# Two early value projections instead of four, first weights on another queue, idle matmuls, and a new order on every engine

### What does this kernel compute?

```python
x = x + layernorm(attn(layernorm(x)))     # attention with RMS-normed q, k
x = x + layernorm(ffn(layernorm(x)))      # rotary attention, then experts

def attn(x):                              # 16 heads of 128
    q, k, v = x @ wq, x @ wk, x @ wv
    scores = rms_norm(q) @ rms_norm(k).T
    return softmax(scores) @ v @ wo

def ffn(x):
    a = layernorm(x)
    q, k, v = a @ wq + bq, a @ wk + bk, a @ wv + bv
    q, k = rotary(q), rotary(k)
    a = softmax(causal(q @ k.T / sqrt(128))) @ v @ wo + bo
    h = x + a
    return h + moe(layernorm(h))          # 4 experts, the 2 best of each token
```

### Which lines change?

The two first weight pieces are issued by ScalarE's queue (`load_first`) instead of behind both tiles of `x`, and tile 0 is loaded and normalised first. After the first transposes come seven more matmuls on zeros, and twelve such matmuls (`idle`, without a wait) stand around the transposes between the layers. Only units 4 and 5 have value projections in banks of their own; those of 6 and 7 go through `ps_proj`, in turn with the queries and keys, and `wait_ring` has each wait for the copy out of the bank's last content. The order of the loads, the split between ScalarE and VectorE, and the lists of all engines are new. No arithmetic of the result changes.

```diff
-LOADS = (0, 1, 2, 4, 5, 6, 3, 8, 9, 10, 7, 12, 13, 14, 11, 18, 22, 15, 26, 30, 16, 17, 20, 21, 24, 25, 19, 28, 29, 23, 27, 31, 32, 33, 34, 35)
+LOADS = (0, 1, 2, 4, 5, 6, 3, 8, 9, 10, 7, 12, 13, 14, 11, 15, 18, 16, 17, 22, 20, 21, 26, 24, 25, 19, 30, 28, 29, 23, 27, 31, 32, 33, 34, 35)
 SPLIT = tuple(p for p in LOADS if p < 4 * NU and (p % 4 < 3 or p // 4 < NG))
-HIGH_ACT = (1, 2, 4, 5, 6, 8, 10, 12, 14, 18, 15, 30, 17, 21, 25, 29)
-HIGH_DVE = (3, 9, 7, 13, 11, 22, 26, 16, 20, 24, 28)
-LOW_POOL = (6, 3, 8, 9, 10, 7, 12, 13, 14, 11, 18, 22, 15, 26, 30, 16, 17, 20, 21, 24, 25, 28, 29)
+HIGH_ACT = (1, 2, 4, 5, 6, 8, 10, 12, 14, 15, 16, 22, 21, 24, 30, 29)
+HIGH_DVE = (3, 9, 7, 13, 11, 18, 17, 20, 26, 25, 28)
+LOW_POOL = (6, 3, 8, 9, 10, 7, 12, 13, 14, 11, 15, 18, 16, 17, 22, 20, 21, 26, 24, 25, 30, 28, 29)
 LOW_DVE = (1, 2, 4, 5)
 TILED = (3, 7)
 WHOLE = tuple(U for U in range(NU) if U not in TILED)
+EARLY_V = (4, 5)
+PROJECTED = tuple((V, i) for V in range(NG, NU) for i in ((0, 1, 2, 3) if V in EARLY_V else (4, 5, 0, 1, 2, 3)))
...
-        ps_v = {0: [ps_tr[0], ps_tr[1], ps_o, ps_y], 1: [ps_s[0], ps_s[1], ps_tr[0], ps_tr[1]]}
+        ps_early_v = [ps_tr, ps_s]
...
-            return 6 * V + i + 1 if layer(V) == 0 else 6 * NG + 4 * (V - NG) + i + 1
+            return 6 * V + i + 1 if layer(V) == 0 else 6 * NG + PROJECTED.index((V, i)) + 1
...
+            load_x(0)
             load_x(1)
-            load_x(0)
-            load_first(1)
-            load_first(0)
+            load_small()
             load_pair(1)
-            load_small()
             load_pair(2)
             load_pair(4)
+            load_pair(6)
             load_pair(5)
-            load_pair(6)
             load_pair(3)
             load_pair(8)
+            load_pair(9)
+            load_pair(10)
+            load_pair(13)
...
+            load_first(0)
+            load_first(1)
             load_ident()
+            first_constants()
+            xT_high(0, 0)
             first_high(0)
-            xT_high(0, 0)
             first_high(1)
-            first_constants()
             xT_high(0, 1)
             split_high(1)
             square_sums(0, 0)
+            split_high(2)
             square_sums(0, 1)
-            split_high(2)
             square_sums(0, 2)
...
             set_zeros()
             tile_stats(0, 0)
+            tile_mean(0, 0)
             tile_stats(0, 1)
-            tile_mean(0, 0)
             tile_mean(0, 1)
             norm(0, 0)
             norm(0, 1)
+            xT_low(0, 0)
             first_low(0)
-            xT_low(0, 0)
             first_low(1)
...
             inverse_pair(3, 0, 0)
+            inverse_pair(3, 1, 0)
             normalise_pair(3, 0, 0)
-            split_high(26)
-            inverse_pair(3, 1, 0)
-            split_high(16)
             normalise_pair(3, 1, 0)
-            o_low(2, 1)
+            split_high(20)
             row_max_pair(3, 0, 1)
             row_max_pair(3, 1, 1)
...
             xT_first(1, 1)
-            split_high(20)
+            split_high(26)
             xT_low(1, 1)
-            norm_h0(1)
             rotate_a(4, 0)
             rotate_a(4, 1)
             rotate_a(4, 2)
+            rotate_a(4, 3)
             rotate_b(4, 0)
             rotate_b(4, 1)
             rotate_sum(4, 0)
             rotate_sum(4, 1)
-            split_high(24)
             rotate_b(4, 2)
             rotate_b(4, 3)
-            rotate_a(4, 3)
             rotate_sum(4, 2)
+            rotate_sum(4, 3)
+            split_high(25)
             row_max(4, 0)
...
+            def idle(n):
+
                 for _ in range(n):
                     pe.matmul(ps_tr[0][:, 0:P], zeros[:], zeros[:], start=True, stop=True)
 
...
             def project_v(V, t):
 
-                pe.wait_ge(xT_high_done[t], 2)
-                pe.wait_ge(*high_of(4 * V + 2))
-                if t == 0 and V < NG + 2:
-                    wait_head(pe, probsT_copied, NG - 1, last_head(NG - 1, V - NG))
-                elif t == 0 and V == NG + 2:
-                    wait_pair(pe, o_done, NG - 1, 0 if NG - 1 in TILED else 1)
-                elif t == 0:
-                    pe.wait_ge(y_saved, 1)
-                    wait_pair(pe, o_done, NG - 1, 1)
-                elif V < NG + 2:
-                    pe.wait_ge(xT_full_done[0], 2)
-                    pe.wait_ge(xT_full_done[1], 2)
-                else:
-                    pe.wait_ge(v2_copied[0], V - NG - 1)
-                rows_matmuls(ps_v[t][V - NG], 4 * V + 2, t, False, True).then_inc(v_proj_done[t], 1)
+                p = 4 * V + 2
+                pe.wait_ge(*high_of(p))
+                if V in EARLY_V:
+                    n = EARLY_V.index(V)
+                    pe.wait_ge(xT_high_done[t], 2)
+                    if t == 0:
+                        wait_head(pe, probsT_copied, NG - 1, last_head(NG - 1, n))
+                    else:
+                        pe.wait_ge(xT_full_done[0], 2)
+                    rows_matmuls(v_bank(V, t), p, t, False, True).then_inc(v_proj_done[t], 1)
+                else:
+                    wait_ring(V, 4 + t)
+                    rows_matmuls(v_bank(V, t), p, t).then_inc(proj_done, 1)
+
+            def wait_ring(V, i):
+
+                n = PROJECTED.index((V, i))
+                if n >= 2:
+                    U, j = PROJECTED[n - 2]
+                    pe.wait_ge(*((qk_biased, 4 * (U - NG) + j + 1) if j < 4 else (v2_copied[j - 4], U - NG + 1)))
...
-            keep_warm(11)
-            keep_warm(1)
+            keep_warm(12)
             transpose_x(0, 0)
             transpose_x(0, 1)
+            keep_warm(7)
...
+            idle(7)
             transpose_x(1, 0)
+            idle(5)
+            project_v(4, 0)
             transpose_x(1, 1)
-            project_v(4, 0)
+            project_v(5, 0)
             project_qk(4, 0)
-            project_v(4, 1)
             project_qk(4, 1)
             project_qk(4, 2)
             project_qk(4, 3)
-            project_v(5, 0)
+            project_v(4, 1)
             project_v(5, 1)
             project_qk(5, 0)
             project_qk(5, 1)
-            project_v(6, 0)
             scores(4, 0)
             scores(4, 1)
...
+            project_v(6, 0)
+            project_v(6, 1)
+            transpose_probs(4, 0)
             project_qk(6, 0)
             project_qk(6, 1)
-            scores(4, 2)
-            scores(4, 3)
-            project_v(7, 0)
-            project_v(7, 1)
+            transpose_probs(4, 1)
+            project_qk(6, 2)
+            project_qk(6, 3)
```

More of the change, by code:

```diff
@@ L257, in wait_used, with wait_projected @@
                 wait_out(engine, V)
-            elif kind == 2 and layer(V):
-                engine.wait_ge(v_proj_done[1], V - NG + 1)
+            elif kind == 2 and V in EARLY_V:
+                engine.wait_ge(v_proj_done[1], EARLY_V.index(V) + 1)
             else:
-                engine.wait_ge(proj_done, proj_count(V, 2 + kind if layer(V) else 2 * kind + 1))
+                engine.wait_ge(proj_done, proj_count(V, 5 if kind == 2 else 2 + kind if layer(V) else 2 * kind + 1))
         def landed(p):
             return w_in[slot(p)], 16 * (LOADS.index(p) // NL + (slot(p) > 0))
+        def wait_projected(engine, V, i):
+            if (V, i) in PROJECTED:
+                engine.wait_ge(proj_done, proj_count(V, i))
+            else:
+                engine.wait_ge(v_proj_done[i - 4], EARLY_V.index(V) + 1)
         def high_of(p):
@@ L355, in _ @@
             swap_halves(4, 3)
-            load_pair(28)
+            load_pair(27)
             swap_halves(5, 0)
             swap_halves(5, 1)
+            swap_halves(5, 3)
+            load_pair(23)
+            swap_halves(5, 2)
+            swap_halves(6, 0)
             load_pair(29)
-            swap_halves(5, 2)
-            swap_halves(5, 3)
+            swap_halves(6, 3)
             load_pair(32)
-            load_pair(27)
-            load_pair(33)
-            swap_halves(6, 0)
+            swap_halves(6, 2)
+            swap_halves(6, 1)
             load_pair(34)
-            swap_halves(6, 1)
-            swap_halves(6, 3)
-            swap_halves(6, 2)
             swap_halves(7, 0)
+            load_pair(31)
+            load_pair(35)
             swap_halves(7, 2)
             swap_halves(7, 1)
-            load_pair(35)
             swap_halves(7, 3)
-            load_pair(31)
+            load_pair(33)
             store(0)
@@ L432, in _ @@
             rms_power(2, 0)
+            split_low(10)
             rms_power(2, 1)
-            split_low(10)
+            split_low(7)
+            split_low(12)
             rms_power(2, 2)
             rms_power(2, 3)
-            split_low(7)
-            split_low(12)
             split_low(13)
+            split_low(14)
+            split_low(11)
             rms_power(3, 0)
             rms_power(3, 1)
-            split_low(14)
             rms_power(3, 2)
+            split_low(15)
```

(155 more changed lines are left out.)

397 lines of the change are left out of this document (172 added, 225 removed).

### Where does the old version spend its time?

How to read it: one execution, slowest core, us unless ns; L and a number is a source line. 1 busy time by engine, 2 the same in 40 slices (tenths; PEclk the granted TensorE clock), 3 DMA queues, 4 the chain that set the end, 5 groups by cost and what they waited for, 6 DMA issues and landing times.

```text
span 213.2 us, 4015 instructions; the slowest of 8 cores (206.3 to 213.2 us)
## 1 busy us (share of the span) xinstructions
PE 191.5 (90%) x1202; PEld 171.5 (80%) x1202; DVE 160.3 (75%) x454; ACT 132.9 (62%) x443; POOL 90.3 (42%) x78
## 2 busy tenths in 40 slices
PE   8699999999999999499189995799999999999990
PEld 8586888979999989499079984789999888989880
DVE  2549998989779959854843499979899787235884
ACT  2489989788899888143026622658868858366210
POOL 1044688797964697941347064506100000014311
PEclk9889999999999999769859999699999999999997
DMA  5999970007710714300303963487424900000001
GB/s 93 297 309 321 326 264 2 0 3 258 222 44 14 238 47 162 133 6 0 98 0 71 241 184 98 98 291 205 101 52 106 234 5 5 0 3 2 0 0 49
DMA packets 13549, 24.42 MB, mean 115 GB/s; under 512 B 1364, under 2 KB 2136, under 8 KB 13528
## 3 DMA queue, kind: packets, MB, share of 16 engines
q1 hardware_dynamic: 13384, 24.10, 39.1%
q10 hardware_dynamic: 144, 0.07, 0.1%
HBM read 19.70 MB, written 0.26 MB: 94 GB/s over the span
## 4 chain that ended last, share of the span: by engine, by line
PE 58%; DVE 15%; ACT 9%; issue 8%; DMA 5%; POOL 2%; SPq 1%; POOLq 0%; DVEq 0%; ACTq 0%
PE ps_proj L1438 10%; PE ps_proj L1494 8%; PE ps_s L1520 5%; PE ps_tr L1570 4%; PE ps_s L1523 3%; PE ps_y L1657 3%; PE ps_proj L1657 3%; PE ps_proj L1653 3%; DMA swapped<-biased 3%; DMA w_whole<-in_weights 2%; PE ps_o L1613 2%; DVE probs L1035 2%; PE ps_o L1609 2%; ACT squares L535 2%; PE ps_tr L1438 2%
## 5 line engine op out<-in xcount | busy, mean ns | idle before, releaser
L392 POOL TENSOR_TENSOR w_low<-w_whole,w_high 128x1024 fp32r<-128x1024 f32 x23 | 58.1, 2540 | 26.1 <-DVE w_high L928 14.7
L399 POOL TENSOR_TENSOR rstd<-var_eps,minus_half 128x1 f32<-128x1 f32 (+1 forms) x10 | 6.0, 609 | 64.4 <-DVE var_eps L858 64.4
L971 DVE TENSOR_TENSOR qk_rows<-biased,packed 128x512 f32<-128x512 f32 x16 | 16.0, 1027 | 5.7 <-ACT biased L523 5.7
L546 ACT ACTIVATE probs<-probs,neg_max 128x128 f32<-128x128 f32 (+1 forms) x24 | 10.8, 467 | 12.0 <-DVE neg_max L994 11.9
L405 POOL TENSOR_TENSOR rstd_qk<-meansq,minus_half_qk 128x4 f32<-128x4 f32 x16 | 17.1, 1069 | 1.3
L485 ACT ACTIVATE w_high<-w_whole 128x1024 fp32r<-128x1024 f32 x16 | 17.1, 1079 | 0.6 <-PE ps_s L1438 0.6
L1438 PE MATMUL ps_proj<-w_high,xT_high 128*128 128x512 f32 x40 | 14.4, 437 | 2.0 <-ACT xT_high L506 1.6
L1494 PE MATMUL ps_proj<-xT_high,w_high 128*128 128x256 f32 x64 | 12.1, 315 | 4.2 <-ACT biased L523 4.2
L976 DVE TENSOR_TENSOR swapped<-swapped,packed 128x512 f32<-128x512 f32 x16 | 12.9, 819 | 3.8 <-DMA swapped<-biased 3.8
L535 ACT ACTIVATE squares<-ps_proj 128x128 f32<-128x128 f32 x56 | 14.8, 299 | 1.2 <-PE ps_proj L1438 1.1
L1494 PEld LDWEIGHTS ps_proj<-xT_high,w_high 128*128 128x128 f32 x64 | 10.1, 208 | 4.9 <-issue 4.3
(11 more groups left out here) (216 smaller groups left out, 603.9 us busy)
## 6 DMA issues: line engine op xcount, KB each, us to landing
w_whole<-in_weights SPq DMA_DIRECT2D x35, 512.0 KB, 6.5
swapped<-biased SPq DMA_DIRECT2D x32, 128.0 KB, 2.4
w_whole<-in_weights SPq DMA_DIRECT2D x2, 256.0 KB, 5.1
packed<-in_pack SPq DMA_DIRECT2D x1, 320.0 KB, 13.5
x<-in_x SPq DMA_DIRECT2D x2, 128.0 KB, 2.3
out<-final SPq DMA_DIRECT2D x2, 128.0 KB, 1.8
bo_sb<-in_bo SPq DMA_DIRECT2D x1, 128.0 KB, 9.4
packed<-in_pack ACTq DMA_DIRECT2D x1, 64.0 KB, 2.5
```

The costliest lines, as they stand in the source:

```text
L392: pool.tensor_tensor(w_low[:, slot(p)], w_whole[:, slot(p)], w_high[:, high_slot(p)].bitcast(F32), ALU.subtract).then_inc(low_done[0], 1)
L546: last = act.activation(probs[:, hd, t, 0:n], src, ACT.Exp, scale=1.0 if layer(U) == 0 else -1.0, bias=neg_max[:, hd, t:t + 1], accum_out= ...
L971: dve.tensor_tensor(qkT_pair(i), biased[:, i].rearrange("p (h t) -> p h t", h=2), rope(0), ALU.mult).then_inc(rot_a_done, 1)
```

### How long did it take before?

| | |
|---|---|
| median of 3 runs | 214.31 us (213.91 to 215.87) |
| the profiled execution | 215.29 us; span of its slowest core 213.2 us |
| spans of the 8 cores | 206.3 to 213.2 us, granted clock 0.945 (slowest) to 0.983 |
| TensorE busy | 191.5 us (90%) |
| VectorE busy | 160.3 us (75%) |
| ScalarE busy | 132.9 us (62%) |
| GpSimd busy | 90.3 us (42%) |
| the chain that ended last | PE 58%, DVE 15%, ACT 9%, issue 8%, DMA 5% |

### What did the forecast say?

TensorE was taken to bound the kernel, with gains where it idles and its clock then falls. Terms 1.0 + 1.7 + 1.8 + 1.8 - 0.3 = 6.0 us off 214.3 gave 208.3 us, range 204 to 212.

### Did it help?

New time over old: 0.9566, so faster.

The changed kernel took 205.36 us, median of 4 runs (204.13 to 205.93), against 214.12 us (213.91 to 215.87): a ratio of 0.9566, 95% interval 0.9495 to 0.9637, so 8.8 us less. The profiled execution took 204.13 us; its cores spanned 196.5 to 201.9 us, where before they spanned 206.3 to 213.2.

What follows compares the result with a forecast made beforehand.

Steps and rivals of the forecast that it cites:

- End of the first layer: TensorE's 3.3 us wait for VectorE's normalisation: moving two of VectorE's weight copies away and spreading GpSimd's splits otherwise saves 1.7 us.
- Border, idle matmuls: Between the layers, 5.1 us idle: idle matmuls fill the unshortened chain of norms, so the clock shouldn't fall; 1.8 us off.
- Second layer: 4.2 us waiting for ScalarE's biased copy: two value projections later and unit 4's rotations ahead of its softmax save 1.8 us.
- Cost of the shared banks: Later value projections share two projection banks with queries and keys, so each waits for a copy: 0.3 us back.
- Start: First projection at 8.38 us: first weights issued beside the input from another queue, and the input's copy first, save 1.0 us.
- Tail: End of the kernel: the same work in nearly the same order, so nothing won.

### Why the prediction came out in its range, and where its steps missed

The main cause of the 8.8 us is a conflict between VectorE and GpSimd at the end of the first layer, which the new order avoids. In the kernel before, GpSimd ran four weight splits of 2.4 us back to back, and VectorE's softmax normalisations, which read and write SBUF, each stood behind one whole split: two operations took 4.80 us. TensorE waited 3.3 us for them, and behind that its granted clock was at half (1.2 instead of 2.4 GHz) for 3.4 to 6.8 us on six of the eight cores. In the new order the splits end as the normalisations begin. With the four splits of the kernel before cut into pieces of a quarter, and nothing else changed, the pair took 1.57 us, the wait 0.8 us, and the kernel became 2.1% faster (ratio 0.9789, 0.9741 to 0.9838), about half of the change's 4.3%. This wait and the clock behind it are 5.0 of the 9.1 us by which the cores' mean span became shorter. With one copy put back ahead of the normalisations in the changed kernel, a split began 0.03 us before them, they took 3.25 us instead of 1.12, and the stage that ends at the border took 4.2 us more in the mean of the cores.

The Trainium skill, page "SBUF — State Buffer", section "Who interferes with whom", has this as a rule: a VectorE instruction in a mode that uses both port pairs contends with GpSimd for the shared pair, and whichever was issued first blocks the other for its whole length; a VectorE instruction outside these modes with at most one input in SBUF does not contend. The traces agree: single normalisations took 2.45 us beside splits of 2.4 us, and a copy out of PSUM took 0.68 us in the middle of them. Which mode the normalisations run in stands in no row.

- **End of the first layer, forecast 1.7 us: right in kind, much too small.** The forecast took half of the 3.3 us of waiting, because as many splits remained. It held that moving two of VectorE's weight copies was the cure. Moved alone behind the normalisations they shifted the wait to the next ones (4.1 us). What counts is whether a split is running when a normalisation begins. That none is in the changed kernel was not foreseen, and it is close: on every core a split ends within 0.2 us of their start. And the forecast left out the clock behind this wait. The stage from the first projection to the border shrank by 7.6 us, of which 3.3 are this wait, 1.7 the clock behind it (half of 3.4 us, the mean of the eight cores), and some 1.6 the shorter wait for the border's first transpose. Another 1.4 us is the low clock of the start, which lay behind the first projection before (3.3 us in the mean of the cores) and lies ahead of it now (0.4 us behind it), so part of it is paid in the start's loss. A new wait of 0.9 us for a copy of VectorE in the first layer takes some of this back.
- **Border, idle matmuls, forecast 1.8 us: right for the clock, wrong on the chain and on the size.** The forecast said that the norms' chain would not get shorter. With tile 0's norms first it did: between the starts of TensorE's last matmul of the first layer and of the first transpose lay 2.5 us instead of 4.2. The forecast's 1.8 us came from eighteen matmuls of one core, which give 1.7 us at most (half of 2.56 us, and 0.43 us between 1.88 and 1.45); the traces before have 3.4 us of half clock at the border on five cores and 6.8 on three, which costs half of that, 2.3 us in the mean. The idle matmuls held the clock: without them it fell to 0.57 again, for 6.8 us on all four cores compared, and the second layer's stage took 78.1 instead of 75.4 us in the profiled executions (over all executions the cores took only 1.0 us more). Added alone to the kernel before they won nothing, since the second layer then waited 3.8 instead of 1.8 us for its weights' copy and the clock fell there.
- **Second layer, forecast 1.8 us from 4.2 us of waiting for ScalarE's biased copy: the wait was read from one core.** Only the slowest core waited 4.2 us for it; six of the others waited 1.6 to 1.8 us, and for VectorE's weight copy. The stage became 3.0 us shorter. About 1.9 us of this is the clock (3.7 us at half before in the mean of the cores, none after), which belongs to the border's term. TensorE's idle time there fell by 1.5 us, from 2.7 to 1.2, so the 1.8 us were near in size and came from another wait than the one named. Which part the two later value projections have was not tried alone.
- **Cost of the shared banks, forecast 0.3 us: not seen.** In the second layer TensorE's list of waits after the change has none ahead of a projection on any core.
- **Start, forecast 1.0 us won: wrong, 2.0 us were lost.** The forecast looked only at when the weights and the copy came. The weights were put ahead of the identity on ScalarE's queue, and the identity, without which nothing can be transposed, landed 5.1 to 6.9 us after its issue instead of 2.5 to 3.6. With the identity issued first, the first projection began at 9.1 us, against 11.1 in the changed kernel and 10.2 with the changed kernel's order on the same chip, and the same as before the change. The forecast also put the seven new matmuls on zeros at nothing: on the slowest core they took 3.2 us at half clock and ended after the projection's inputs had been ready for 1.5 us. They were not taken out alone. The Trainium skill, page "DMA: Bandwidth & Descriptors", section "Issuing engines are not separate DMA queues", says that transfers started by different engines share the same DMA engines, and that another issuing engine saves only the time to issue. The traces agree that they share: in the mean of the cores the first weights were issued 0.9 us earlier and landed 1.8 us earlier, but the input beside them took 4.4 us instead of 2.8.
- **Tail, forecast nothing: right**, 23.7 us before and after.

The forecast of 6.0 us was thus a sum of terms that missed in both directions, of which the ones set too small weighed more. That the measured 205.36 us lies in the range of 204 to 212 is in part luck: the first layer's gain was set too small by more than the start's was set too large.

### What carries over to other kernels?

Where a VectorE operation takes several times its usual time, look at what GpSimd runs beside it, and either keep long GpSimd instructions away from operations that the critical chain needs, or cut them into pieces: four pieces instead of one gave half of this change's gain. Count a wait of TensorE together with the half clock that follows, on all cores and not on the slowest alone; and fill a gap only when nothing later would swallow what it wins. What every later step needs, however small it is, is issued ahead of large transfers.

### What was not expected of the hardware?

- Cutting four splits of 2.4 us (9.86 us together) into sixteen of a quarter (11.83 us) made GpSimd slower and the kernel 2.1% faster.
- The price of a wait in clock differs between cores that do the same work. After the wait of 3.3 us in the kernel before, two cores had 6.8 us at half clock, four had 3.4 and two none. After a wait of 2.5 us in the changed kernel with one copy put ahead, all eight cores had 3.4 us.
- Twelve idle matmuls added alone to the kernel before made the cores no faster (median span 210.8 against 208.2 us), although they kept TensorE busy through the border.
